# Mamba and mixture-of-experts layer: routing operations spread over other engines, unit slots moved, softplus parts added by DMA

## The edit

The softplus addition becomes a DMA that GpSimd's queue issues and that adds `dtu` into `dt`. In the routing, the probabilities are no longer divided by their sum (the final weights are normalised over the chosen eight in either form), and ScalarE adds the 1.0 to the gate's exponential, makes the mask with Relu and scales the weights. Units move to other steps, and other steps are in `ON_POOL` (15 before and after). The waits on `dt_ready` are renumbered, which is not shown.

```diff
             def store_rows(q):
-                sp.wait_ge(route, ROUTES * q + ROUTES)
+                sp.wait_ge(weights_ready, q + 1)
...
             def step_sizes(p, hf):
                 pool.wait_ge(soft, 4 * p + 2 * hf + 2)
-                pool.tensor_tensor(halves(dt, hf), halves(dt, hf), halves(dtu, hf), ALU.add).then_inc(dt_ready, 1)
+                pool.sem_inc(passed, 1)
+                pool.dma_start(halves(dt, hf).rearrange("p j l -> p (j l)"), halves(dtu, hf).rearrange("p j l -> p (j l)"),
+                               accum_op=ALU.add).then_inc(dt_added[hf], 16)
 
             def step_inputs(p, hf):
-                pool.wait_ge(dt_ready, 6 * p + 3 * hf + 1)
+                pool.wait_ge(dt_added[hf], 16 * p + 16)
                 pool.tensor_tensor(halves(dtu, hf), halves(dt, hf), halves(xc, hf), ALU.mult).then_inc(dt_ready, 1)
-                wait_apart(pool, dt_ready, 6 * p + 3 * hf + 2)
+                wait_apart(pool, dt_ready, 4 * p + 2 * hf + 1)
                 pool.memset(dt[:, JH * hf:JH * hf + JH, 0:1], FAR).then_inc(dt_ready, 1)
...
             def router_exp(q):
-                act.wait_ge(route, q * ROUTES + 2)
-                for i in range(NT):
-                    act.activation(pr[:, i, :], lg[:, i, 0:E], ACT.Exp, bias=negmax[:, i:i + 1],
-                                   accum_out=esum[:, i:i + 1])
+                act.wait_ge(route, q * ROUTES + 1)
+                for i in range(NT):
+                    act.activation(pr[:, i, :], lg[:, i, 0:E], ACT.Exp, bias=negmax[:, i:i + 1])
                 act.activation(eg.unsqueeze(2), lg[:, :, E:E + 1], ACT.Exp, scale=-1.0).then_inc(exp_ready, 1)
+                act.wait_ge(exp_ready, 2 * q + 1)
+                act.activation(gate_s, eg, ACT.Identity, bias=1.0).then_inc(exp_ready, 1)
+
+            def weights(q):
+                act.wait_ge(route, q * ROUTES + 3)
+                act.activation(maskb[:, :, :], rep[:, :, :], ACT.Relu, scale=-1.0).then_inc(mask_ready, 1)
+                act.wait_ge(route, q * ROUTES + ROUTES)
+                for i in range(NT):
+                    m = act.activation(rows[:, i, DM:ROW], pr[:, i, :], ACT.Identity, scale=s8[:, i:i + 1])
+                m.then_inc(weights_ready, 1)
...
             def count(q):
-                pe.wait_ge(route, q * ROUTES + MASK_STEP)
+                pe.wait_ge(mask_ready, q + 1)
...
                 dve.wait_ge(post_read, q * POST_USES + POST_R + 1)
-                dve.tensor_reduce(negmax, lg[:, :, 0:E], AX.X, ALU.max, negate=True).then_inc(route, 2)
+                dve.tensor_reduce(negmax, lg[:, :, 0:E], AX.X, ALU.max, negate=True).then_inc(route, 1)
 
             def choose(q):
-                at = [q * ROUTES + 2]
-
-                def link(i):
-                    i.then_inc(route, 1)
-                    at[0] = at[0] + 1
-                    wait_apart(dve, route, at[0])
-
-                def wide(t, w):
-                    return t.unsqueeze(2).broadcast_to([P, NT, w])
-
-                dve.wait_ge(exp_ready, q + 1)
-                dve.reciprocal(rsum, esum)
-                link(dve.tensor_scalar(gate_s, eg, 1.0, None, ALU.add))
+                dve.wait_ge(exp_ready, 2 * q + 2)
                 dve.reciprocal(gate_s, gate_s)
-                link(dve.tensor_tensor(pr[:, :, :], pr[:, :, :], wide(rsum, E), ALU.mult))
                 for i in range(NT):
                     k = dve.max(top[:, i, :], pr[:, i, :])
-                link(k)
-                for i in range(NT):
-                    dve.match_replace(rep[:, i, :], top[:, i, :], pr[:, i, :], -1.0)
-                link(dve.tensor_reduce(s8, top[:, :, :], AX.X, ALU.add))
-                dve.reciprocal(s8, s8)
-                link(dve.tensor_tensor(rep[:, :, :], rep[:, :, :], pr[:, :, :], ALU.not_equal))
-                link(dve.tensor_copy(maskb[:, :, :], rep[:, :, :]))
-                link(dve.tensor_tensor(pr[:, :, :], pr[:, :, :], rep[:, :, :], ALU.mult))
-                dve.tensor_tensor(rows[:, :, DM:ROW], pr[:, :, :], wide(s8, E), ALU.mult).then_inc(route, 1)
+                k.then_inc(route, 1)
+                wait_apart(dve, route, q * ROUTES + 2)
+                for i in range(NT):
+                    k = dve.match_replace(rep[:, i, :], top[:, i, :], pr[:, i, :], -1.0)
+                k.then_inc(route, 1)
+                dve.tensor_reduce(s8, top[:, :, :], AX.X, ALU.add).then_inc(route, 1)
+                dve.wait_ge(route, q * ROUTES + 4)
+                dve.reciprocal(s8, s8).then_inc(route, 1)
...
-ON_POOL = (0, 1, 6, 10, 13, 14, 15, 16, 18, 20, 22, 23, 24, 26, 30)
-
-ROUTES, MASK_STEP = 10, 8
+ON_POOL = (0, 4, 10, 12, 13, 14, 15, 16, 19, 21, 22, 24, 25, 27, 28)
+
+ROUTES = 5
-AFTER_Z = 2
-AFTER_S = 2
-AFTER_D = 1
+AFTER_Z = 1
+AFTER_S = 0
+AFTER_D = 0
-AFTER_G = 1
+AFTER_G = 2
-AFTER_XT = 1
-AFTER_R = 2
+AFTER_XT = 0
+AFTER_R = 1
-AFTER_SU = 2
+AFTER_SU = 1
-SUM_X = 14
-MOMENTS0 = 18
+SUM_X = 17
+MOMENTS0 = 20
-SIZES = (29, 10)
-INPUTS = (29, 10)
+SIZES = (28, 8)
+INPUTS = (29, 9)
-Z_AT = (7, 9, 12, 14)
-SKIP_AT = (31, 12)
+Z_AT = (6, 12, 13, 15)
+SKIP_AT = (30, 13)
-SILU_Z = 17
-SILU_HID = 23
+SILU_Z = 29
+SILU_HID = 24
-D_AT = 24, 24, 0, 1
-SOFT_AT = ((26, 28), (6, 7))
-Y_AT = (2, 2, 3, 4)
+D_AT = (24, 25, 0, 0)
+SOFT_AT = ((26, 27), (1, 6))
+Y_AT = (2, 3, 4, 5)
-G_AT = (8, 9)
-V_AT = (10, 11)
-MT_AT = (12, 12)
-XT_AT = (15, 16)
+G_AT = (7, 8)
+V_AT = (10, 12)
+MT_AT = (13, 13)
+XT_AT = (16, 16)
-ROUTER_EXP = 20
-SG_AT = (19, 20, 21, 22)
-SU_AT = (23, 24, 25, 26)
-CHOOSE = 23
+ROUTER_EXP = 18
+SG_AT = (18, 19, 20, 22)
+SU_AT = (25, 26, 27, 28)
+WEIGHTS = 29
+CHOOSE = 25
-DN_AT = (28, 30)
+DN_AT = (29, 30)
```

More of the change, by code:

```diff
@@ L97, in mamba_moe @@
         maskb = sb("maskb", [P, NT, E], BF16)
-        small = sb("small", [P, 6, NT])
+        small = sb("small", [P, 4, NT])
         cnt = [sb(f"cnt{h}", [E, L]) for h in range(2)]
@@ L104, in mamba_moe @@
         outb = mT[:, :, :].rearrange("p f l -> p (f l)")
-        negmax, esum, rsum, s8, eg, gate_s = (small[:, i, :] for i in range(6))
+        negmax, s8, eg, gate_s = (small[:, i, :] for i in range(4))
         tau, first, loc = (dt[:, 0, i * E:(i + 1) * E] for i in range(3))
@@ L153, in mamba_moe @@
         soft = sem("soft")
+        dt_added = [sem(f"dt_added{f}") for f in range(2)]
         dt_ready = sem("dt_ready")
@@ L168, in mamba_moe @@
         exp_ready = sem("exp_ready")
+        mask_ready, weights_ready = sem("mask_ready"), sem("weights_ready")
         hid_ready = sem("hid_ready")
@@ L370, in scan_input @@
                 if n == 0:
-                    pool.wait_ge(dt_ready, 6 * b + 3 * hf + 2)
+                    pool.wait_ge(dt_ready, 4 * b + 2 * hf + 1)
                 if hf == 0 and n % BCN == 0:
@@ L523, in decays @@
                 if n == 0:
-                    act.wait_ge(dt_ready, 6 * b + 3 * hf + 3)
+                    act.wait_ge(dt_ready, 4 * b + 2 * hf + 2)
                 s = (hf * N + n - 2) % NS
@@ L569, in begin_conv @@
                     wait(act, summed, (p - 1) * NS + hf * N + 1)
-                    wait(act, dt_ready, 6 * p - 6 + 3 * hf + 2)
+                    wait(act, dt_ready, 4 * p - 4 + 2 * hf + 1)
                 act.activation(xc[:, j, :], prbank, ACT.Identity, bias=cb_sb[:, j:j + 1],
@@ L584, in scale_skip @@
             def scale_skip(p, hf):
-                act.wait_ge(dt_ready, 6 * p + 3 * hf + 2)
+                act.wait_ge(dt_ready, 4 * p + 2 * hf + 1)
                 act.wait_ge(prep_full, p * PREP_USES + PREP_S + 1)
@@ L733, in post_at @@
                     router_exp(q)
+                if s == WEIGHTS:
+                    weights(q)
                 if s == C_AT + AFTER_C:
```

## The program it belongs to

```python
dt = jax.nn.softplus(dt @ dt_proj_w.T + dt_proj_b)        # 512 channels, 512 tokens
y = _selective_scan(xc, dt, A, Bm, Cm, D)                 # 16 states per channel
...
shared = _silu(gu[:, :Is]) * gu[:, Is:] @ shared_down_w
shared = shared * jax.nn.sigmoid(x @ shared_gate_w)
logits = x @ gate_w                                       # 64 experts
probs = jax.nn.softmax(logits.astype(jnp.float32), axis=-1)
w, idx = jax.lax.top_k(probs, TOP_K)                      # TOP_K = 8
w = (w / jnp.sum(w, axis=-1, keepdims=True)).astype(x.dtype)
```

## The kernel as it stood

| | us |
|---|---|
| time, median of 3 runs (4972.02 to 4981.13) | 4976.88 |
| time of the profiled execution | 4968.66 |
| its span | 4966.9 |
| GpSimd (POOL) busy | 4167.7 (84%) |
| VectorE (DVE) busy | 4132.1 (83%) |
| TensorE (PE) busy | 3806.3 (77%) |
| ScalarE (ACT) busy | 3220.0 (65%) |

### One profiled run, no edit

How to read it: one execution, slowest core, us unless ns; L and a number is a source line. 1 busy time by engine, 2 the same in 40 slices (tenths; PEclk the granted TensorE clock), 3 DMA queues, 4 the chain that set the end, 5 groups by cost and what they waited for, 6 DMA issues and landing times.

```text
span 4966.9 us, 56503 instructions
## 1 busy us (share of the span) xinstructions
PE 3806.3 (77%) x16000; PEld 2357.7 (47%) x16000; DVE 4132.1 (83%) x4214; ACT 3220.0 (65%) x4799; POOL 4167.7 (84%) x2223
## 2 busy tenths in 40 slices
PE   4677888877877878887877878887877878876465
PEld 2444445544444445454544445554444445543343
DVE  3888998888889999888888998888888998885433
ACT  4666777766667777676767777776667777763111
POOL 4988899888888899888888899888888898883476
PEclk7788888888888888888888888898888888888767
DMA  2122112222222112222222112222222102220566
GB/s 108 73 84 74 57 48 77 84 84 80 84 84 77 55 41 83 84 84 80 84 84 82 55 37 81 84 84 80 84 84 83 59 35 78 79 79 11 144 156 135
DMA packets 138165, 389.74 MB, mean 78 GB/s; under 512 B 14496, under 2 KB 97632, under 8 KB 104560
## 3 DMA queue, kind: packets, MB, share of 16 engines
q1 hardware_dynamic: 123504, 362.73, 20.0%
q0 software_dynamic: 14336, 23.08, 2.5%
HBM read 333.17 MB, written 52.59 MB: 78 GB/s over the span
## 4 chain that ended last, share of the span: by engine, by line
POOL 55%; issue 27%; DVE 8%; PE 5%; ACT 2%; DMA 1%; POOLq 1%; SPq 0%; DVEq 0%; ACTq 0%
POOL hs L375 31%; POOL hs L384 14%; DVE ps L1164 3%; POOL dt L425 3%; POOL dtu L429 3%; DVE hs L1164 1%; POOL rstd L397 1%; DVE stats L1036 1%; POOL hs L469 1%; PE ps L799 1%; PE ps L909 1%; DVE small L1102 1%; POOL out L492 1%; PE ps L843 1%; POOL hs L484 1%
## 5 line engine op out<-in xcount | busy, mean ns | idle before, releaser
L375 POOL TENSOR_TENSOR hs<-dtu,b_all 128x1024 f32<-128x1024 f32 x1024 | 2397.0, 2361 | 67.0 <-PE ps L799 63.1
L533 ACT ACTIVATE ps<-dt,neg_a 128x512 f32<-128x512 f32 x2048 | 1328.4, 683 | 670.3 <-DVE hs L1174 338.6
L799 PEld LDWEIGHTS ps<-ident,hs 128*128 128x128 f32 x8192 | 1058.4, 155 | 606.2 <-issue 431.3
L1164 DVE TENSOR_TENSOR_SCAN ps<-ps,hs 128x1024 f32<-128x1024 f32 x544 | 1242.8, 2285 | 88.2 <-POOL hs L375 67.6
L384 POOL TENSOR_TENSOR hs<-hs,c_all 128x1024 f32<-128x1024 f32 x480 | 1132.6, 2360 | 212.9 <-DVE hs L1164 212.9
L799 PE MATMUL ps<-ident,hs 128*128 128x128 f32 x8192 | 1190.2, 296 | 134.6 <-POOL hs L384 133.8
L1164 DVE TENSOR_TENSOR_SCAN hs<-ps,hs 128x1024 f32<-128x1024 f32 x480 | 1087.5, 2277 | 51.4 <-ACT ps L533 44.7
L909 PE MATMUL ps<-mT,w_sgu 128*128 128x512 f32 x1024 | 616.3, 734 | 311.0 <-DVE hid L1121 201.7
L1174 DVE TENSOR_TENSOR hs<-ps,c_all 128x1024 f32<-128x1024 f32 x544 | 666.0, 1224 | 35.5
L909 PEld LDWEIGHTS ps<-mT,w_sgu 128*128 128x128 f32 x1024 | 212.9, 231 | 505.9 <-DVE hid L1121 212.8
L823 PE MATMUL ps<-xnT,w_in 128*128 128x512 f32 x512 | 295.2, 706 | 124.1 <-DVE xc L1054 121.6
(11 more groups left out here) (132 smaller groups left out, 4750.7 us busy)
## 6 DMA issues: line engine op xcount, KB each, us to landing
b_all<-bc SPq DMA_DIRECT2D x128, 1024.0 KB, 8.0
c_all<-bc SPq DMA_DIRECT2D x128, 1024.0 KB, 9.7
table<-rows SPq DMA_DIRECT2D x32, 640.0 KB, 12.8
xin<-x SPq DMA_DIRECT2D x32, 512.0 KB, 3.5
out<-mT SPq DMA_DIRECT2D x32, 512.0 KB, 3.7
c_all<-egu_w SPq DMA_DIRECT2D x64, 256.0 KB, 2.9
c_all<-edown_w SPq DMA_DIRECT2D x64, 128.0 KB, 3.0
counts<-cnt SPq DMA_DIRECT2D x32, 128.0 KB, 2.4
```

The lines of the kernel that those rows point to most:

```text
L375: pool.tensor_tensor(ring(h, hf, n), dtu[:, JH * hf:JH * hf + JH, :], b_all[:, n, :].unsqueeze(1).broadcast_to([P, JH, L]), ALU.mult)\
L533: i = act.activation(state_of(n)[:, k, :], dt[:, j, :], ACT.Exp, scale=neg_a[:, j, n:n + 1])
L799: m = pe.matmul(ybank[:, i, k * P:(k + 1) * P], ring(h, hf, n)[:, k, i * P:(i + 1) * P], ident[:, :], start=False, stop=(n == N - 1), is_t ...
L1164: dve.tensor_tensor_scan(inputs if s in ON_POOL else whole, whole, inputs, 0.0, ALU.mult, ALU.add).then_inc(state_ready, 1)
```

## Expected

A turn was taken as GpSimd's work plus its waiting: 139.8 - 7.0 - 4.7 + 3 = 131 us. About 30 full turns at 8.7 us give 260 us off 4977, so 4720 us, between 4600 and 4870.

## On the chip

Change in run time: -7.1%.

The kernel after the change takes 4622.08 us (median of 4 runs, 4619.01 to 4625.51), against 4974.45 us for the kernel before in the same session: a ratio of 0.9293, 95% interval 0.9276 to 0.931.

A forecast was written before the change was run, and what follows sets the result against it.

The forecast's parts named there:

- The softplus addition: On GpSimd: two additions of 2365 ns leave each turn, 4.7 us; two accumulating transfers replace them, with 3 us of new waiting.
- The tie: In the routing: the end of VectorE's 8.47 us addition of 1.0 looks tied to GpSimd falling idle.
- most of the 7.03 us goes: GpSimd's 7.03 us standstill until VectorE's next scan mostly goes if the addition's end is tied to GpSimd falling idle.
- The way to a slower kernel: Both accumulating transfers land no sooner than the table's store, 12.8 us; GpSimd waits 16.8 us a turn, about 5130 us.
- The softplus wait: GpSimd's wait for the softplus logarithm, 4.44 us, stays as it is, since logarithm and use both move one step earlier.

## Afterwards

### Why the prediction was right, and where its terms were mis-sized

**The main cause is the stall in the routing, and it is shown.** The kernel went from 4974 to 4622 us (ratio 0.9293) because the routing on VectorE no longer contains an operation that, in most turns, waits until GpSimd falls idle. The new routing alone in the old kernel gave 4657.6 us, ratio 0.9396. Putting a single instruction back into the new kernel, the addition of 1.0 to a 128x4 tile on VectorE, took it to 4970.3 us, ratio 1.0022. In that run the instruction lasted 12257 ns in the mean, and in all 31 routings within the turns it ended 0.02 to 0.03 us after GpSimd's last instruction. The new routing also leaves VectorE less to do behind the stall (2.0 us from its first instruction to the scan, where 4.6 us lay between the end of the held addition and the scan). In the old kernel these two were not separated; in the new one the single addition, held longer than in the old kernel (12.3 against 7.1 us in the mean), takes back the whole gain.

**The tie that the prediction went by holds in most turns, and not in all.** It said that the addition's end looks tied to GpSimd falling idle, from one stall of 8.47 us. In the old kernel 25 of the 31 routings within the turns show it: the addition was passed over at three or more boundaries between GpSimd's instructions, ended 0.02 to 0.04 us after the last of them, and GpSimd then waited 6.2 to 7.0 us. In the other six it got in behind the instruction that was running, after 0.94 to 1.47 us. The product and the cast behind it were then held for one GpSimd instruction each (2.31 and 2.22 us), GpSimd's wait was 3.6 us, and from this addition to that of the next turn it took 136.6 us in the mean, against 140.5 for the other turns between 439 and 4350 us. One of the six in the timeline:

```profile
2117.54 2.34 POOL L384 TENSOR_TENSOR hs<-hs,c_all 128x1024 f32<-128x1024 f32 x1
2118.56 1.34 DVE L1102 TENSOR_SCALAR small<-small 128x4 f32<-128x4 f32 x1
2119.84 2.34 POOL L375 TENSOR_TENSOR hs<-dtu,b_all 128x1024 f32<-128x1024 f32 x1
...
2130.75 2.35 POOL L384 TENSOR_TENSOR hs<-hs,c_all 128x1024 f32<-128x1024 f32 x1 [3.57 <-DVE hs L1164]
```

What lets the addition in early in some turns stays open.

The Trainium skill, in "SBUF — State Buffer", section "Who interferes with whom", says that VectorE operations with two SBUF inputs, and copies, casts and scalar additions in a two-port mode, contend with GpSimd instructions that read SBUF, such as those here, for one exclusive pair of ports. No run here shows the ports themselves, but the runs agree on who is held: the scalar addition (7112 ns in the mean before), the product of two SBUF tiles once that is gone (754 to 7315 ns), and the cast (294 ns in the median, 2224 at the most). In the new kernel VectorE's reciprocals (151 and 178 ns), maximum (206), match-and-replace (209) and reductions (175 and 420) are not held beside a busy GpSimd. The same section of the Trainium skill gives the pair to whoever issues first, for the whole instruction, and blocks the other. The six short cases agree with a wait of one instruction. In the other 25 the addition was passed over at several boundaries, so there the wait was longer than one instruction, and the measurement decides.

**It took the removal of the whole group.** The prediction said that the change takes this addition and every pair product of the routing off VectorE. Moving only the addition gained 0.35% (4944.4 against 4961.4 us), since the next product was held for 7.3 us in the mean in its place.

**The term that was mis-sized: "most of the 7.03 us goes".** It counted one wait a turn, GpSimd's for VectorE's next scan, 210 us over 30 turns. The new routing alone gave 304 us, 9.5 us for each of the 32 routings. That wait fell from 212.9 to 9.4 us, 6.4 a routing, close to the estimate. But VectorE's lateness also reached GpSimd by two other ways that the sum left out: through TensorE, whose work for the shared expert stood still with VectorE (67.0 to 3.8 us, 2.0 a routing), and through the chain to the softplus logarithm (158.6 to 121.3 us, 1.2). TensorE's clock has a part in the first of these. In the turn with the 8.47 us stall:

```profile
2261.54 1.95 PE L909 MATMUL ps<-mT,w_sgu 128*128 128x512 f32 x4
...
2274.55 3.56 PE L909 MATMUL ps<-mT,w_sgu 128*128 128x512 f32 x4 [6.46 <-DVE hid L1121]
```

The first four matmuls ran at a granted clock of 1.00 (the upper level, 2.4 GHz). The second four, after 6.46 us of standing still, ran at 0.55, close to the lower level of 1.2 GHz. How much of the 2.0 us is the clock was not separated.

**The softplus addition was sized nearly right.** The forecast was 4.7 us a turn off GpSimd and 3 us of issue and waiting for the transfer. Issue took 55.4 us and waiting 57.6 us, together 3.5 us for each of the 32 (3.4 beyond the 5.0 us that it waited there before). With the addition put back on GpSimd the kernel took 4662.4 instead of 4622.1 us, so the transfer is worth 40 us (49 by the ratios 0.9392 and 0.9293), against the 51 us that 1.7 us in 30 turns make.

**The way to a slower kernel did not come.** It assumed that the transfer lands as late as the table's store, 12.8 us. The transfer landed in 4.6 us, a little over one step of the loop (128.4 / 32 = 4.0 us), and the wait for it came to 57.6 us over 64 transfers, 0.9 us each. That 12.8 us was a poor yardstick: the store itself lands in 3.8 us in the new kernel.

**The softplus wait was left as it was, and was not.** The prediction left GpSimd's wait for the softplus logarithm (4.44 us in its turn) unchanged, since the logarithm and its use both move one step earlier. It fell from 158.6 to 77.5 us, and it is not the same wait. In the old kernel all of it stood before the addition for the first half of the channels. In the new one only 14.0 us stand there, before the first turn, and 63.5 us stand before the transfer for the second half. For that half the reading was wrong: the logarithm moves one step (7 to 6), but the addition two (10 to 8). The two issues of one turn of the new kernel:

```profile
2128.01 0.77 POOL L428 DMA_DIRECT2D dt<-dtu  x1
...
2173.86 0.94 POOL L428 DMA_DIRECT2D dt<-dtu  x1 [1.96 <-ACT dtu L619]
```

With the new routing alone the wait is 121.3 us, still all in the first half. With the new steps too, and the addition still on GpSimd, it is 64.3 us, 51.4 of it in the second half, and the wait for the scan rises from 9.4 to 81.2 us. So the new steps by themselves gain nothing that can be seen: 4657.6 us without them, 4662.4 with them.

In all, the prediction had 8.7 us for each of 30 turns, 260 us, and the kernel gained 352. By the profile's idle and busy times GpSimd gained 10.7 us for each of 32: 4.8 of the wait for the scan, 2.0 for TensorE, 2.5 for softplus and 4.7 of work, less 3.4 for the transfer. The wait for the scan gave 4.8 and not the 6.4 of the new routing alone, since the new steps brought some of it back. So the mechanism and the path were right, the 7.0 us of the sum were too much, and two terms that it put at nothing gave 4.5 us. These errors partly offset each other, which is luck, and the time still came out 98 us below the 4720 us forecast, near the lower end of its range (4600).

### What to carry to other kernels

Where a tiny VectorE instruction takes microseconds and ends just when GpSimd falls idle, count what every engine waits for behind it, not the instruction. Take away every operation of that kind in the stretch, or the next one takes over the stall, as here (7315 ns in the mean in place of 7112). Keep GpSimd's back-to-back stretches clear of the VectorE operations that were held here: products of two SBUF tiles, scalar additions and casts from SBUF to SBUF. By itself the new routing cost ScalarE 35.6 us more of busy time (3220.0 to 3255.6), in a kernel that became 304 us faster.

### What was not expected of the hardware

One VectorE instruction on 128x4 elements a turn costs 7.8% of the new kernel's time (1.0022 against 0.9293), and its length follows GpSimd's list: 7.1 us in the mean in the old kernel, 12.3 us at the new steps, 0.14 us at its shortest. That shortest case is the last routing of the kernel before, after the turns, with GpSimd idle from 4574.30 to 4635.75 us; first the instruction's summary (ns: min/median/max), from the view of its line:

```profile
L1102 DVE TENSOR_SCALAR small<-small x32: 138/8280/13789, 299.3 to 4591.4; 128x4 f32<-128x4 f32 x32
```

And that case in the timeline:

```profile
4591.38 0.14 DVE L1102 TENSOR_SCALAR small<-small 128x4 f32<-128x4 f32 x1
```

Changes also did not add up. With the old routing in place, the new steps and the transfer made the kernel slower (5040.4 against 4961.4 us, ratio 1.0162), and with the new routing they made it faster (ratio 0.9293 against 0.9396): the same placement changed its sign with the stall. Whether the steps or the transfer turned it was not tried.
